# Two stages of a graph network's kernel: a state-space scan whose next chunk begins inside the current one, and an edge sort whose bucket bases are added in two bf16 pieces

**Trace summary.** The page is one execution under the profiler, slowest core; times in us unless marked ns, Lnnn a source line. Parts: engine busy times, 40 slices in busy tenths (PEclk is TensorE's granted clock), DMA queues, the critical chain, the costliest instruction groups (busy, mean ns, idle before and its releaser), DMA issues. The chain is left out here.

```text
span 12593.3 us, 138608 instructions
## 1 busy us (share of the span) xinstructions
PE 8385.9 (67%) x33835; PEld 5926.6 (47%) x33842; DVE 7667.9 (61%) x12863; ACT 2527.0 (20%) x7237; POOL 6459.4 (51%) x6431
## 2 busy tenths in 40 slices
PE   8466666666757988889228888888455553081967
PEld 2345555555545658888215555555211211061634
DVE  3578888888754545552637777777577785635011
ACT  0111111111011111112102222222333331021211
POOL 0677777777656727777127777777223331100011
PEclk5778888888878995555558888888677776595878
DMA  0167777777211011111233333333100002002022
GB/s 16 56 197 226 227 226 227 227 226 221 75 54 41 32 34 19 8 8 8 92 94 96 97 95 97 96 97 96 47 0 0 0 0 65 22 4 82 10 69 86
DMA packets 600288, 1062.24 MB, mean 84 GB/s; under 512 B 184468, under 2 KB 406264, under 8 KB 599288
## 3 DMA queue, kind: packets, MB, share of 16 engines
q0 software_dynamic: 312128, 770.26, 22.4%
q1 hardware_dynamic: 288056, 290.76, 7.4%
HBM read 913.33 MB, written 147.26 MB: 84 GB/s over the span
## 5 line engine op out<-in xcount | busy, mean ns | idle before, releaser
L423 POOL DMA_INDIRECT e_kv<-kv_tab,e_idx x1968 | 1864.8, 948 | 625.8 <-issue 601.9
L423 POOL DMA_INDIRECT h_rows<-proj_tab,h_idx x1624 | 1750.4, 1078 | 537.5 <-issue 430.1
L1001 PE MATMUL e_po<-e_kv,ident 128*128 128x256 f32 x3936 | 1265.8, 492 | 780.2 <-DVE e_kv L1043 780.2
L2074 PE MATMUL h_pa<-h_msg,h_oh 128*128 128x260 f32 x3240 | 1242.2, 507 | 399.8 <-DVE acc L2142 391.3
L699 POOL DMA_INDIRECT pairs_tab<-rec,spot x1024 | 1095.8, 1070 | 779.3 <-PEq L163 329.5
L1001 PEld LDWEIGHTS e_po<-e_kv,ident 128*128 128x128 f32 x3936 | 975.0, 254 | 1009.4 <-DVE e_kv L1043 817.4
L423 POOL DMA_INDIRECT g_hrow<-h_tab,g_idx x1080 | 1020.2, 945 | 329.0 <-issue 326.2
L2359 POOL TENSOR_TENSOR b_hC<-b_hs,b_Cs 128x448 f32<-128x448 f32 x448 | 509.9, 1159 | 1170.6 <-DVE b_hs L2417 1038.3
L2074 PEld LDWEIGHTS h_pa<-h_msg,h_oh 128*128 128x128 f32 x3240 | 645.5, 231 | 897.5 <-DVE acc L2142 844.7
L2286 PE MATMUL b_ps<-b_hC,ident 128*128 128x448 f32 x896 | 521.6, 716 | 378.0 <-POOL b_hC L2359 378.0
L2142 DVE TENSOR_TENSOR acc<-acc,h_pa 128x260 f32 x1616 | 680.2, 421 | 65.1 <-issue 25.0
(11 more groups left out here) (568 smaller groups left out, 15429.7 us busy)
## 6 DMA issues: line engine op xcount, KB each, us to landing
o_tab<-e_out SPq DMA_DIRECT2D x246, 132.0 KB, 3.4
s_part<-o_tab SPq DMA_DIRECT2D x82, 396.0 KB
e_kv<-kv_tab,e_idx POOLq DMA_INDIRECT x1968, 3.7
h_rows<-proj_tab,h_idx POOLq DMA_INDIRECT x1624
expert_tab<-n_y SPq DMA_DIRECT2D x28, 896.0 KB, 3.6
u_y<-expert_tab SPq DMA_DIRECT2D x7, 3584.0 KB, 12.3
g_hrow<-h_tab,g_idx POOLq DMA_INDIRECT x1080, 2.3
pairs_tab<-rec,spot POOLq DMA_INDIRECT x1024, 2.1
```

The costliest lines, as they stand in the source:

```text
L423: pool.indirect_dma_start(rows, None, table, bass.IndirectOffsetOnAxis(ap=idx_slot, axis=0)).then_inc(done, 16)
L1001: ins = pe.matmul(po[:, u % 2, 0:D], env["ident"][:], kv[:, u % KV, j, D:2 * D], start=(j == 0), stop=(j == SLOT - 1))
L2074: pe.matmul(pa[:, u, 0:PW], oh[:, n % SLOTS, u, :], msg[:, n % SLOTS, u, :], start=True, stop=True).then_inc(made, 1)
```

**Old kernel.**

| | us |
|---|---|
| median of 3 runs (lowest to highest) | 12597.96 (12595.22 to 12617.3) |
| the profiled execution's own time | 12595.09 |
| its span | 12593.3 |
| VectorE busy over the span | 7667.9 |
| sort's bucket loop, 47 to 298 us of the span: PE busy, VectorE busy of 251.0 | 246.28, 65.15 |
| granted TensorE clock there (1.00 is full) | 0.50 |
| state-space stage, 8905 to 10512 us: PE, VectorE, ScalarE, GpSimd busy of 1607.0 | 859.13, 1220.20, 571.16, 509.87 |
| granted TensorE clock there | 0.73 |
| VectorE's copies of the state there (L2421, 224 of 169 ns) | 37.8 |

**Computes.**

```python
src = jnp.concatenate([edge_index[0], loops])
dst = jnp.concatenate([edge_index[1], loops])
...
denom = jax.ops.segment_sum(ee, dst, num_segments=M)
agg = jax.ops.segment_sum(msg, dst, num_segments=M)
...
xz = xs @ in_proj_w.T
xc, z = jnp.split(xz, 2, axis=-1)
xp = jnp.pad(xc, ((K - 1, 0), (0, 0)))
xc = sum((xp[k:k + n] * conv_w[:, k] for k in range(K))) + conv_b
xc = jax.nn.silu(xc)
dbc = xc @ x_proj_w.T
dt = jax.nn.softplus(dbc[:, :DT_RANK] @ dt_proj_w.T + dt_proj_b)
Bm = dbc[:, DT_RANK:DT_RANK + D_STATE]
Cm = dbc[:, DT_RANK + D_STATE:]
A = -jnp.exp(A_log)
dA = jnp.exp(dt[:, :, None] * A)
dBx = (dt * xc)[:, :, None] * Bm[:, None, :]

def step(h, t):
    dA_t, dBx_t, C_t = t
    h = dA_t * h + dBx_t
    return (h, h @ C_t)
_, y = lax.scan(step, jnp.zeros((xc.shape[1], D_STATE), xs.dtype), (dA, dBx, Cm))
y = y + xc * D_param
y = y * jax.nn.silu(z)
return y @ out_proj_w.T
```

**Change tried.** In the sort, the base of each bucket is kept as two bf16 numbers in two row ranges of one tile: the part over 512, less an offset of 135, and the remainder. One bf16 matmul with a column that holds 512 and 1 spreads their sum, where an f32 matmul spread the base. The counts are therefore made twice, on rows 0 to 49 and 64 to 113; the offset is added back where the positions become integers.

In the state-space stage the loop over chunks is unrolled, and the front of chunk g + 1 is cut into pieces that each engine does behind chosen steps of chunk g; what the front writes has two buffers. B is spread twice in a step, once for each channel group, into a ring of three PSUM banks. VectorE multiplies in place there and the scan reads its input from PSUM. The copy of the state goes from VectorE to ScalarE. The gated sum of a chunk is written behind step 1 of the next one. Only the first chunk's front stands ahead of the steps. In the diff the removed lines of the state-space function, which stand above, are left out.

```diff
     HALF = ET2 // 2
+    UP = 64
+    ROWS = UP + NBK
...
                 for a in range(2):
-                    ins = pe.matmul(ps[0:NBK, a, :], choose[:, NBK - 1 - b:2 * NBK - 1 - b], mask[:, b, a * HALF:(a + 1) * HALF],
+                    ins = pe.matmul(ps[0:ROWS, a, :], choose[:, NBK - 1 - b:NBK - 1 - b + ROWS], mask[:, b, a * HALF:(a + 1) * HALF],
...
                 for a in range(2):
                     half = slice(a * HALF, (a + 1) * HALF)
-                    pe.matmul(ps[:, 2 + 2 * (b % 2) + a, :], env["ident"][0:NBK, b:b + 1].to_broadcast([NBK, P]), base[:, half],
+                    pe.matmul(ps[:, 2 + 2 * (b % 2) + a, :], which[0:ROWS, b:b + 1].to_broadcast([ROWS, P]), piece[:, half],
                               start=True, stop=False)
                     ins = pe.matmul(ps[:, 2 + 2 * (b % 2) + a, :], strict16[:], mask[:, b, half], start=False, stop=True)
...
+            link(dve.memset(choose[:, NBK - 1 + UP:NBK + UP], 1.0))
+            link(dve.memset(piece[:], 0.0))
+            link(dve.memset(strict2[:], 0.0))
+            link(dve.scalar_tensor_tensor(which[:], env["ident"][:, UP:ROWS], float(1 << SHIFT), env["ident"][:, 0:NBK], ALU.mult, ALU.add))
...
-            totals = flat(0)[0:NBK, :]
-            link(dve.tensor_tensor_scan(upto[:], every[0:NBK, 0:1].to_broadcast([NBK, ET2]), totals, 0.0, ALU.mult, ALU.add))
...
-            dve.tensor_scalar(begun[:], seq[:], num[:, 2:3], None, ALU.is_ge).then_inc(based, 1)
+            link(dve.tensor_scalar(piece_i[:], base[:], float(1 << SHIFT - 1), None, ALU.add))
+            link(dve.tensor_scalar(piece_i[:], piece_i[:], SHIFT, None, ALU.logical_shift_right))
+            link(dve.tensor_copy(upto[:], piece_i[:]))
+            link(dve.tensor_scalar(piece[UP:ROWS, :], upto[UP:ROWS, :], float(-MID), None, ALU.add))
+            link(dve.scalar_tensor_tensor(piece[0:NBK, :], upto[0:NBK, :], float(-(1 << SHIFT)), base[0:NBK, :], ALU.mult, ALU.add))
+            dve.tensor_scalar(begun[:], seq[:], num[0:NBK, 2:3], None, ALU.is_ge).then_inc(based, 1)
...
                 dve.copy_predicated(pos[:], mask[:, b, :].bitcast(mybir.dt.uint16), flat(2 + 2 * (b % 2))).then_inc(kept, 1)
             dve.wait_ge(kept, NBK)
-            link(dve.tensor_copy(spot[:], pos[:]))
+            link(dve.tensor_scalar(spot[:], pos[:], float(MID << SHIFT), None, ALU.add))
...
+        RING, CBANK, FRONT = (2, 3, 4), 5, 6
+        HSL, ASL, AHEAD_A = 3, 4, 2
...
+        dt = sb("b_dt", [P, 2, KC, TC])
+        du = sb("b_du", [P, 2, KC, TC])
+        dA = sb("b_dA", [P, ASL, KC, TC])
+        hs = sb("b_hs", [P, HSL, KC, TC])
+        Cs = sb("b_Cs", [P, HSL, TC])
+        hC = sb("b_hC", [P, HSL, KC, TC])
...
         @block.tensor
         def _(pe):
+            def in_part(g, m):
+                wait(pe, dt_read, 2 * g if m < 2 else 0)
+                wait(pe, in_read, g * 4 + m - 1 if m >= 2 else 0)
+                for k in range(KC):
+                    ins = pe.matmul(ps[:, FRONT + m % 2, 0:TC], w_in[:, k, m * P:(m + 1) * P], xT[:, k, g * TC:(g + 1) * TC],
+                                    start=(k == 0), stop=(k == KC - 1))
+                ins.then_inc(in_made, 1)
+            def front(g, n):
+                if n == 0:
+                    in_part(g, 0)
+                    in_part(g, 1)
+                elif n == 2:
+                    in_part(g, 2)
+                    in_part(g, 3)
+                elif n == 6:
+                    pe.wait_ge(siluc, g * 2 + 1)
+                    pe.wait_ge(in_read, g * 4 + 4)
+                    for k in range(KC):
+                        ins = pe.matmul(ps[0:DTR, FRONT, 0:TC], w_r[:, k, :], cv[:, g % 2, k, :], start=(k == 0), stop=(k == KC - 1))
+                    ins.then_inc(dbc_made, 1)
+                    for k in range(KC):
+                        ins = pe.matmul(ps[0:NBC, FRONT + 1, 0:TC], w_bc[:, k].rearrange("p j m -> p (j m)"), cv[:, g % 2, k, :],
+                                        start=(k == 0), stop=(k == KC - 1))
+                    ins.then_inc(dbc_made, 1)
+                elif n == 8:
+                    for k in range(KC):
+                        pe.wait_ge(dbc_copied, g * 2 + 1 + k)
+                        pe.matmul(ps[:, FRONT + k, 0:TC], w_dt[:, k * P:(k + 1) * P], low_dt[:], start=True, stop=True).then_inc(dt_made, 1)
+            def add_y(m):
+                g, n = divmod(m, DS)
+                pe.wait_ge(hC_ready, m + 1)
+                if n == 0:
+                    wait(pe, y_done, g)
+                for k in range(KC):
+                    ins = pe.matmul(ps[:, k, 0:TC], env["ident"][:], hC[:, m % HSL, k, :], start=(n == 0), stop=(n == DS - 1))
+                ins.then_inc(y_added, 1)
             pe.wait_ge(loaded, 16 * LOADS)
...
+            pe.wait_ge(selected, 3)
+            for n in range(DS):
+                front(0, n)
+            for m in range(LAST):
+                g, n = divmod(m, DS)
+                if n == 0:
+                    pe.wait_ge(split, g + 1)
                 for k in range(KC):
...
+                    wait(pe, scanned, m * KC + k - 2)
+                    pe.matmul(ps[:, ring(m, k), 0:TC], select[:, n:n + 1].to_broadcast([NBC, P]), parts[:, g % 2, :],
+                              start=True, stop=True).then_inc(b_made, 1)
+                wait(pe, c_copied, m)
+                pe.matmul(ps[:, CBANK, 0:TC], select[:, DS + n:DS + n + 1].to_broadcast([NBC, P]), parts[:, g % 2, :],
+                          start=True, stop=True).then_inc(c_made, 1)
+                if m >= 2:
+                    add_y(m - 2)
+                if g + 1 < CHUNKS:
+                    front(g + 1, n)
+            add_y(LAST - 2)
+            add_y(LAST - 1)
...
         @block.scalar
         def _(act):
...
+            def front(g, n):
+                p = g % 2
+                if n == 1:
+                    wait(act, tail_kept, g)
+                    for k in range(KC):
+                        act.wait_ge(in_made, g * 4 + 1 + k)
+                        act.copy(xc[:, k, CONV - 1:], ps[:, FRONT + k, 0:TC]).then_inc(in_read, 1)
+                elif n == 3:
+                    wait(act, y_done, g - 1)
+                    for k in range(KC):
+                        act.wait_ge(in_made, g * 4 + 3 + k)
+                        act.copy(z[:, p, k, :], ps[:, FRONT + k, 0:TC]).then_inc(in_read, 1)
+                elif n == 5:
+                    act.wait_ge(conved, g + 1)
+                    act.activation(cv[:, p], cv[:, p], ACT.Silu).then_inc(siluc, 1)
+                    act.wait_ge(in_read, g * 4 + 4)
+                    act.activation(z[:, p], z[:, p], ACT.Silu).then_inc(siluc, 1)
+                elif n == 7:
+                    wait(act, dt_made, 2 * g)
+                    act.wait_ge(dbc_made, g * 2 + 1)
+                    act.copy(low_dt[:], ps[0:DTR, FRONT, 0:TC]).then_inc(dbc_copied, 1)
+                    wait(act, split, g)
+                    act.wait_ge(dbc_made, g * 2 + 2)
+                    act.copy(rest[:], ps[0:NBC, FRONT + 1, 0:TC]).then_inc(dbc_copied, 1)
+                elif n == 9:
+                    wait(act, exped, g)
+                    for k in range(KC):
+                        act.wait_ge(dt_made, g * 2 + 1 + k)
+                        act.activation(mag[:, k, :], ps[:, FRONT + k, 0:TC], ACT.Abs, bias=col[:, 1, k:k + 1])
+                        act.activation(dt[:, p, k, :], ps[:, FRONT + k, 0:TC], ACT.Relu, bias=col[:, 1, k:k + 1]).then_inc(dt_read, 1)
+                elif n == 10:
+                    act.wait_ge(dt_read, g * 2 + 2)
+                    wait(act, du_ready, g)
+                    act.activation(u[:], mag[:], ACT.Exp, scale=-1.0).then_inc(exped, 1)
+                elif n == 11:
+                    act.wait_ge(exped, g + 1)
+                    act.activation(lg[:], u[:], ACT.Ln, bias=1.0).then_inc(logged, 1)
+            def decay(m):
+                g, n = divmod(m, DS)
+                if n == 0:
+                    act.wait_ge(du_ready, g + 1)
+                wait(act, scanned, (m - ASL + 1) * KC)
+                for k in range(KC):
+                    ins = act.activation(dA[:, m % ASL, k, :], dt[:, g % 2, k, :], ACT.Exp, scale=A[:, k, n:n + 1])
+                ins.then_inc(dA_ready, 1)
             act.wait_ge(loaded, 16 * LOADS)
             act.activation(A[:], A[:], ACT.Exp).then_inc(ready, 1)
             act.wait_ge(ready, 1)
             act.mul(A[:], A[:], -1.0).then_inc(ready, 1)
             act.wait_ge(ready, 2)
...
+            for n in range(DS):
+                front(0, n)
+            for m in range(AHEAD_A):
+                decay(m)
+            for m in range(LAST):
+                g, n = divmod(m, DS)
+                act.wait_ge(c_made, m + 1)
+                wait(act, hC_ready, m - HSL + 1)
+                act.copy(Cs[:, m % HSL, :], ps[:, CBANK, 0:TC]).then_inc(c_copied, 1)
+                if g + 1 < CHUNKS:
```

(83 more changed lines are left out.)

**Outcome.** New time over old: 0.952, so faster.

| | before | after |
|---|---|---|
| median us (runs) | 12602.59 (8) | 12000.56 (8) |
| lowest to highest us | 12595.22 to 12620.51 | 11982.95 to 12011.12 |
| span of the profiled execution, us | 12593.3 | 11984.3 |

The kernel became faster: ratio 0.952, 95% interval 0.9509 to 0.953, 602 us.

What follows compares the result with a forecast made beforehand. TensorE was taken to pace the sort's bucket loop and VectorE the state-space stage; 145 us less in the sort and 265 us less in the stage made 12598 - 410 = 12188 us, 8 times in 10 between 12100 and 12300.

Steps and rivals of the forecast that it cites:

- VectorE's waits for the front of a chunk: State-space stage: with the last-sum wait 334 us in 14 chunks; all but about 24 us goes, 310 us less.
- the 448 scans stay at 1.55 us: State-space stage: VectorE's scans were to keep their mean time of 1.55 us, so no gain or loss was counted.
- The strongest case against the forecast: State-space scans reading PSUM take 2.5 us instead of 1.55: 426 us more, 12614 us; no separate chance given.
- The sort: 145 us forecast: Sort's bucket loop: 150 us less from bf16 matmuls, some 5 us more for VectorE's passes; net 145 us less.
- the price of a bf16 matmul: Sort's bucket loop: about 0.47 us each on TensorE, four a bucket, 1.9 us.
- 0.2 us a bucket on top for semaphores: Sort's bucket loop: semaphores were estimated to bring four matmuls from 1.9 to 2.1 us, above the 1.29 us copy.
- The extra passes for the pieces: Sort: making the base's pieces costs VectorE about 5 more passes over 1024 elements, some 5 us.
- The front spread over the steps of the chunk before: State-space stage: spreading the serial front, with all other terms of the stage, was to give net 265 us less.
- TensorE's delays: State-space steps 0, 2 and 6: TensorE can be late with three banks, estimated 2 us a chunk, 27 us more.
- The half multiply: State-space stage: 448 multiplies at an estimated 0.62 us replace 224 at 1.08 us, 36 us more.
- The copy of the state left VectorE: State-space stage: the state copies leave VectorE, 38 us less.
- one more wait of VectorE on its own result per step: State-space stage: one added wait in each step, 20 us more.

**Why the prediction was wrong in size, and right in direction.**

The forecast was 12188 us, 410 us less; the kernel took 12000.56 us, 602 us less. The direction, the two stages and the limiting engine of the state-space stage were right. Two terms were mis-sized, both priced with a duration from the kernel before that did not hold in the new one. The main part of the gain was foreseen: VectorE's waits for the front of a chunk (its projections, convolution, gates and step size) and for its last sum fell from 334 to 24 us. The main part of the 192 us that were not foreseen is that the scans became faster.

**The step that failed: "the 448 scans stay at 1.55 us".** They took 1.147 us. The mean of 1546 ns before was a mixture: the median scan took 1151 ns, and the first scan of nearly every step about 2.02 and up to 2.11 us, because it ran while GpSimd multiplied the step before by C. A scan that reads its step input (what VectorE's multiply makes and the scan adds) from PSUM is not held up: the longest took 1150 ns. In the old order of work, putting the step inputs into PSUM alone took the kernel from 12599.88 to 12403.06 us, 197 us, with scans of 1119 to 1148 ns; taking them back to SBUF in the changed kernel cost 131 us (12131.61 against 12000.56) and brought the mean back to 1556 ns. That it is GpSimd which holds them up, and not SBUF as such, was shown with GpSimd's product cut to 16 of 448 columns: scans from SBUF then took 1138 ns. The strongest case against the forecast, that a scan which reads PSUM might take 2.5 us, had the right term and the wrong sign.

The Trainium skill, "SBUF — State Buffer", section "Who interferes with whom", says that a VectorE instruction with two inputs in SBUF contends with a GpSimd instruction that reads SBUF, one with at most one SBUF input does not (two-port modes aside), and that the second one to be issued blocks until the first is done. The traces of the scans agree, with numbers: before the change, the scan that started 1.07 us before the end of two products took 2.02 us; with the step inputs put back to SBUF in the changed kernel, one that started 0.75 us before the end of a product took 1.70 us; and both ended 0.95 us after GpSimd did; the multiply, which reads one input from PSUM, took 1.08 us beside a product. Copies and a tensor-scalar instruction with one SBUF input were held up in these traces too; whether they ran in a two-port mode no trace shows.

**The sort: 145 us forecast, 177 us measured with the sort changed alone.** The step that was off was the price of a bf16 matmul, 0.47 us, with 0.2 us a bucket on top for semaphores, which gave 2.1 us a bucket. The price came out of a loop that ran at a granted clock of 0.50 (1.2 GHz) although TensorE was busy for 246 of 251 us, mostly with f32. In the new loop TensorE was busy for 2.48 of 2.70 us with bf16 at 0.50, and then the clock rose: 0.97 over the rest of the loop, which is the 2.4 GHz level for nearly all of it. Four matmuls start 0.22 us apart there, so TensorE is done long before the 1.29 us copy is, and VectorE sets the pace at 1.40 us a bucket rather than TensorE at 2.1. While the clock was still at 0.50 the matmuls started 0.42 us apart, four in 1.7 us; so, by an estimate from these numbers, about 50 x 0.4 = 20 us of the miss are price and semaphores, too high even for that clock, and about 50 x 0.3 = 15 us are the clock. The extra passes for the pieces were right: the first copy started 5 us later (51.8 against 46.6 us). Why the clock rises with one mix of matmuls and not with the other no run took apart.

**The front spread over the steps of the chunk before: right in its main term, close in its sum in part by luck.** The stage was forecast 265 us shorter without any gain in the scans; with the front spread and the step inputs in SBUF it was 1603.3 - 1327.2 = 276 us shorter. The waits for the front and for a chunk's last sum were to fall from 334 to 24 us, and did. TensorE's delays were put at 27 us; VectorE's multiply waited 30.3 us for it, 27 times, 2.0 us at the longest. The half multiply was put at 0.62 us and took 0.612. The copy of the state left VectorE (37.8 us) and VectorE never waited for it on ScalarE. One term was missing and went the other way: work that used to run while GpSimd was idle now runs beside its products. The convolution's steps went from 685 to 916 ns, and with five other groups of the front that grew in this way VectorE is busy 68 us longer (84 x 0.231 + 28 x 0.380 + 14 x 0.750 + 14 x 0.755 + 14 x 0.281 + 14 x 0.898 us). That the products are the cause is read from the traces, where the same instructions in the first chunk, with no product beside them, keep their times; no run took it apart.

The luck shows in the kernel with the front spread and the step inputs in SBUF. There 64 us of such longer front instructions and 22 us of scans (675.3 to 697.0) went against the forecast, in no term of it. About two thirds of that were made up by terms that were put too high (TensorE's delays, 9.9 us there instead of 27; one more wait of VectorE on its own result per step, about 8 instead of 20; the halves of the multiply, 26 instead of 36) and by a wait that the sum did not hold and that nearly went, that for ScalarE's decays at the start of the chunks (19.5 to 1.3 us); the rest, and the 11 us beyond the forecast, are many small parts.

So the gain of 602 us is 177 us of the sort and 425 us of the state-space stage; of the latter 131 us go when the step inputs return to SBUF, and 291 us (12599.88 - 177.4 - 12131.61) are the spreading without them. (The 3 us that are left lie between two medians of the kernel before, 12602.59 and 12599.88.)

**What to carry to other kernels.**

Before a mean is carried over into a forecast, look at its shortest, median and longest: here a group of equal instructions with a median of 1151 and a longest of 2110 ns was of two kinds, and what makes the slow kind may be just what the change removes. Where GpSimd works beside VectorE, let VectorE's long instructions on the path have one of their two inputs in PSUM (197 us here in the old order of work, 131 us in the new), and put those that read SBUF alone where GpSimd is idle: the front, moved beside the products, grew by 68 us. A sum that comes out is no proof of its terms. And a matmul's price from a loop at half clock is not its price in a loop with another mix.

**What the runs showed of the hardware that had not been expected.**

Instructions of VectorE with a single SBUF input were held up by GpSimd's products as well, down to a copy of six elements in each partition. Shortest, median and longest after the change, where the shortest is that of the first chunk, with no product beside it:

```profile
L2449 DVE COPY b_xc<-b_small x14: 172/1140/1142, 8723.2 to 9777.2; 128x6 f32<-128x6 f32 x14
...
L2463 DVE TENSOR_SCALAR b_ser<-b_u x14: 627/1440/1443, 8737.4 to 9810.5; 128x896 f32<-128x896 f32 x14
```

Which of the two instructions pays seems to be decided by which starts first. The timeline after the change, at the convolution's first two instructions and at such a copy:

```profile
9351.93 0.49 DVE L2432 TENSOR_SCALAR b_cv<-b_xc,b_conv,b_col 128x448 f32<-128x448 f32 x1
...
9352.09 1.32 POOL L2422 TENSOR_TENSOR b_hC<-b_hs,b_Cs 128x448 f32<-128x448 f32 x1 [0.48 <-DVE b_hs L2502]
9352.46 1.44 DVE L2434 SCALAR_TENSOR_TENSOR b_cv<-b_xc,b_conv,b_cv 128x448 f32<-128x448 f32 x1
...
9777.23 1.13 POOL L2422 TENSOR_TENSOR b_hC<-b_hs,b_Cs 128x448 f32<-128x448 f32 x1 [0.49 <-DVE b_hs L2502]
9777.25 1.13 DVE L2449 COPY b_xc<-b_small 128x6 f32<-128x6 f32 x1
```

The convolution's first instruction starts 0.16 us ahead of the product and keeps its 0.49 us; the product takes 1.32 us instead of 1.13, and the next instruction, which starts behind it, 1.44 us instead of 0.69. The copy starts 0.02 us behind a product and lasts as long as that does. No run set the order of the two by itself.
